# v's rows by SBUF transfers in three groups, the bonus added on VectorE, more buffers and a new order

## The chip, the cores and the metric

One core of a Trainium2 chip runs the kernel. The metric is device time in microseconds (us), as a median over executions. The engines are TensorE (PE: matmuls, and PEld: its weight loads), VectorE (DVE), ScalarE (ACT), GpSimd (POOL) and SyncE (SP, which only issues transfers here). They run in parallel, each takes its instructions strictly in order, and they wait for each other on semaphores.

## The reference

Two transformer layers, one behind the other, on 16 sequences of 64 tokens with 256 features, all in float32. The first is self-attention, cross-attention to a context and an MLP, each with a layer norm ahead and a residual behind. The second is an RWKV block: token-shift mixing, the wkv recurrence, a gate, and a channel-mixing FFN. What the change touches is the recurrence, per head of size 8 (32 heads):

```
a   = k_t[..., :, None] * v_t[..., None, :]          # 8 x 8 per head
out = einsum('bhi,bhij->bhj', r_t, u * a + s)        # u * a is the bonus of the present token
s   = a + w_t[..., :, None] * s                      # over 64 tokens
```

followed by a normalisation of `out` over each head's 8 features, a gate and an output projection.

## The kernel before

The 16 sequences go through in 4 groups (`n` = 0 to 3) of 4 sequences, 256 tokens. Each engine has a list of steps, written out in `ORDER` as `name.index.group`; TensorE's entries also name the PSUM banks that a step takes (`claim` waits until the bank's former user has been copied out). The four lists interleave the attention of one group with the RWKV part of the group before it. Group 3's RWKV part comes last and has only leftovers of group 2 beside it.

The RWKV part of a group, step by step. `norm_turn.3` turns the normalised tokens to features (TensorE), `normed.3` copies them out (ScalarE), `shift.0`, `lerp_in` (VectorE), `lora_in` (TensorE), `lora_out` (ScalarE), `mix.0` (TensorE). `mixing` (VectorE) and `mix_add` (GpSimd) make five mixed inputs in the order of `MIX_ORDER`: 1 is for the decay, 0 for k, 2 for v, 3 for r, 4 for the gate. `decay_in`, `decay_tanh`, `decay_out`, `decay_exp` give the decays `dec`; `kvr.0`, `.1`, `.2` are the projections to k, v, r, and `kvr_out` copies them out to `kT`, `vT`, `rT` (features on partitions).

The recurrence keeps row i of a head's 8 x 8 state on its own partition and the column j in eight planes `wkv[:, j]` of 128 x 512 (two halves of the features, four sequences, 64 tokens). For plane j each head needs its v_j on all its 8 partitions. `spread` (L727) does that on TensorE: a 0/1 matrix times 32 rows of `vT`, eight matmuls of 512 columns a group, into two banks at a time. `kv` (L1206, VectorE) multiplies the bank with `kT` and writes the plane one token later; `state_in` (L961, ScalarE) writes the start state to the first token of each sequence; `scan` runs the recurrence along the plane; `prod` multiplies by r. `wkv_sum` (L738, TensorE) adds up each head's partitions, all eight planes into one bank.

The bonus: `rk_product` (GpSimd) k times r, `bonus` (TensorE) sums it with u over each head, `bonus_value` (VectorE) multiplies by v, and `wkv_bonus` (L751) adds it into the sums' bank with a matmul by the identity. `heads_out` (L968, ScalarE) copies that bank out. `heads_turn` (TensorE) turns it to tokens and takes the mean off, `square`, `head_sums`, 13 `newton` steps and `head_norm` normalise, `y_turn`, `y_out`, `gated` and `wkv_out` lead to `wkv_residual`, and the FFN (`norm_stats.4` to `finish`) and a store end the group.

`warm` steps (L549) are matmuls of 512 columns that nobody reads. Five stand at the start, twelve more are set between the steps from group 1's end on. SP (from L450) issues the loads at the start, then in a loop `load(n + 2)`, `load_ctx(n + 1)` and the store of group n - 1; each waits on SP until its buffer is free or its data are there. `x_mid`, the residual between the layers, and the statistics of the two RWKV layer norms have one buffer for all groups.

Of the kernel before, what the change touches and what calls it, by code (L numbers as in the profile page):

```python
# [71 lines left out]
MIX_ORDER = [1, 0, 2, 3, 4]  # L72
# [10 lines left out]
    weigh.3.1 key.1.1:0 probs_turn.4.0:5 attended_turn.0.1:2 weigh.4.0:56 probs_turn.5.0:4 probs_turn.6.0:7
    attention_out.0.1:3 probs_turn.7.0:7 weigh.5.0 weigh.6.0 weigh.7.0 attended_turn.1.0:5 norm_turn.1.1:6
    attention_out.1.0:7 query.1.1:6 value.1.1:0 norm_turn.2.0:6 scores.1.1:7534 scores_rest.1.1 mlp_up.0.0:2 mlp_up.1.0:5
    mlp_up.2.0:7 mlp_down.0.0:4 mlp_up.3.0:5 mlp_down.1.0 mlp_down.2.0 mlp_down.3.0 probs_turn.4.1:5 probs_turn.5.1:0
    probs_turn.6.1:7 weigh.4.1:54 norm_turn.0.2:0 probs_turn.7.1:7 weigh.5.1 norm_turn.3.0:3 weigh.6.1 weigh.7.1 query.0.2:0
# [5 lines left out]
    weigh.0.2:76 weigh.1.2 weigh.2.2 weigh.3.2 value.1.2:0 attended_turn.0.2:7 norm_turn.4.0:6 attention_out.0.2:4
    norm_turn.3.1:6 ffn_key.0.0:7 ffn_gate.0.0:6 lora_in.0.1:4 norm_turn.1.2:7 mix.0.1:6352 query.1.2:7 ffn_value.0.0:6
    scores.1.2:2753 scores_rest.1.2 kvr.0.1:4 norm_turn.0.3:7 kvr.1.1:2 decay_in.0.1:4 spread.0.1:25 decay_out.0.1:4
    spread.1.1:30 probs_turn.4.2:2 kvr.2.1:4 weigh.4.2:02 probs_turn.5.2:7 spread.2.1:35 mix.4.1:7 probs_turn.6.2:6
    probs_turn.7.2:1 weigh.5.2 weigh.6.2 weigh.7.2 value.0.3:4 attended_turn.1.2:2 query.0.3:0 attention_out.1.2:7
    bonus.0.1:3 gate_in.0.1:0 wkv_sum.0.1:7 wkv_sum.1.1 spread.3.1:53 norm_turn.2.2:2 key.0.3:1 mlp_up.0.2:2 wkv_sum.2.1
    wkv_bonus.0.1 mlp_up.1.2:4 wkv_sum.3.1 scores.0.3:2135 scores_rest.0.3 mlp_up.2.2:6 heads_turn.0.1:1 mlp_down.0.2:4
    mlp_down.1.2 mlp_up.3.2:6 probs_turn.0.3:2 key.1.3:7 y_turn.0.1:3 mlp_down.2.2 probs_turn.1.3:0 wkv_out.0.1:3  # L100
    mlp_down.3.2 probs_turn.2.3:3 probs_turn.3.3:0 weigh.0.3:65 weigh.1.3 weigh.2.3 weigh.3.3 norm_turn.4.1:0 value.1.3:3
    attended_turn.0.3:0 norm_turn.3.2:5 warm.5.0:6 attention_out.0.3:0 ffn_key.0.1:5 lora_in.0.2:0 norm_turn.1.3:6
    mix.0.2:0741 query.1.3:2 decay_in.0.2:7 scores.1.3:2405 scores_rest.1.3 kvr.0.2:7 warm.6.0:4 kvr.1.2:0 decay_out.0.2:4
    spread.0.2:05 spread.1.2:72 warm.7.0:3 kvr.2.2:0 probs_turn.4.3:5 ffn_gate.0.1:3 bonus.0.2:7 probs_turn.5.3:5
    probs_turn.6.3:0 weigh.4.3:34 weigh.5.3 probs_turn.7.3:0 warm.8.0:5 weigh.6.3 weigh.7.3 spread.2.2:50 mix.4.2:2
    attended_turn.1.3:4 spread.3.2:31 attention_out.1.3:2 warm.9.0:3 ffn_value.0.1:0 gate_in.0.2:3 warm.10.0:0
    norm_turn.2.3:2 wkv_sum.0.2:0 wkv_sum.1.2 mlp_up.0.3:2 wkv_sum.2.2 mlp_up.1.3:1 wkv_bonus.0.2 wkv_sum.3.2 mlp_up.2.3:1
# [11 lines left out]
    probs_out.5.0 probs_exp.7.0 probs_out.6.0 probs_out.7.0 attended.1.0 normed.1.1 key_out.1.1 query_out.1.1 normed.2.0
    gelu.0.0 gelu.1.0 probs_exp.4.1 gelu.2.0 value_out.1.1 gelu.3.0 probs_exp.5.1 state_in.0.0 probs_exp.6.1 probs_exp.7.1  # L120
    probs_out.4.1 probs_out.5.1 probs_out.6.1 probs_out.7.1 normed.0.2 normed.3.0 lora_out.0.0 attended.1.1 decay_tanh.0.0
    state_in.1.0 kvr_out.0.0 state_in.2.0 query_out.0.2 kvr_out.1.0 decay_exp.0.0 kvr_out.2.0 normed.2.1 gelu.0.1
    value_out.0.2 state_in.3.0 gelu.1.1 key_out.0.2 gelu.2.1 gelu.3.1 heads_out.0.0 state_in.0.1 square.0.0 probs_exp.0.2
    key_out.1.2 state_in.1.1 probs_exp.1.2 gate_tanh.0.0 state_in.2.1 y_out.0.0 probs_out.0.2 probs_out.1.2 state_in.3.1
    probs_exp.2.2 probs_exp.3.2 probs_out.2.2 probs_out.3.2 attended.0.2 normed.4.0 normed.3.1 ffn_tanh.0.0 ffn_square.0.0
    lora_out.0.1 normed.1.2 query_out.1.2 kvr_out.0.1 value_out.1.2 kvr_out.1.1 probs_exp.4.2 decay_tanh.0.1 decay_exp.0.1
    probs_out.4.2 probs_exp.5.2 normed.0.3 probs_out.5.2 probs_exp.6.2 probs_exp.7.2 probs_out.6.2 probs_out.7.2 kvr_out.2.1
    attended.1.2 query_out.0.3 gate_tanh.0.1 normed.2.2 key_out.0.3 value_out.0.3 gelu.0.2 heads_out.0.1 gelu.1.2 square.0.1
    gelu.2.2 probs_exp.0.3 probs_out.0.3 probs_exp.1.3 y_out.0.1 gelu.3.2 probs_exp.2.3 probs_exp.3.3 probs_out.1.3
    probs_out.2.3 probs_out.3.3 key_out.1.3 state_in.0.2 normed.4.1 attended.0.3 normed.3.2 lora_out.0.2 normed.1.3  # L130
    ffn_square.0.1 query_out.1.3 state_in.1.2 decay_tanh.0.2 kvr_out.0.2 probs_exp.4.3 kvr_out.1.2 value_out.1.3
    decay_exp.0.2 state_in.2.2 probs_exp.5.3 kvr_out.2.2 probs_out.4.3 probs_exp.6.3 probs_exp.7.3 ffn_tanh.0.1
    probs_out.5.3 probs_out.6.3 probs_out.7.3 attended.1.3 normed.2.3 gate_tanh.0.2 state_in.3.2 gelu.0.3 state_in.0.3
# [1339 lines left out]
```

## Time and profile before

| | |
|---|---|
| median of 3 runs | 362.28 us (361.56 to 362.49) |
| the profiled execution's own time | 361.42 us |
| its span, first to last instruction | 359.6 us |
| busy: TensorE | 320.2 us (89%) |
| busy: VectorE | 260.9 us (73%) |
| busy: ScalarE | 161.3 us (45%) |
| busy: GpSimd | 107.8 us (30%) |
| mean granted TensorE clock | 0.975 |

The busy time of an engine is the time in which it executes an instruction; waits on semaphores are not in it. A float32 matmul leaves two records in the trace, so the count of records is twice that of the matmuls. The granted clock is a share of full speed; its two levels are 1.0 (2.4 GHz) and 0.5 (1.2 GHz), and a mean over a stretch lies between. A share over the whole span mixes the crowded middle with the thin end; the tables by stage below keep them apart.

### The profile page before, as it was taken

Reading aid. Unit: us, or ns where it says so; the run is one execution under the profiler, and the core shown is the slowest. Engines: PE = TensorE matmul, PEld = TensorE weight load, DVE = VectorE, ACT = ScalarE, POOL = GpSimd, SP = SyncE. Lnnn points to the kernel's source line nnn. Section 1 sums busy time; section 2 is a strip of 40 time slices with the busy share of each in tenths; the row PEclk is TensorE's granted clock in tenths of the full one; section 3 lists DMA queues with packets and bytes.
Section 4 is the critical chain, followed back from the end, with each engine's and each line's share of the span. In section 5 each row is a group of like instructions: output and inputs, shape, how many; then the busy total and the mean of one; then the engine's idle time right before and its main releaser. Section 6 shows DMA issues by size and latency. Waiting matters only on the chain. (4 is left out here: it accounts for less than half of the span.)

```text
span 359.6 us, 6369 instructions
## 1 busy us (share of the span) xinstructions
PE 320.2 (89%) x2410; PEld 233.5 (65%) x2410; DVE 260.9 (73%) x543; ACT 161.3 (45%) x329; POOL 107.8 (30%) x105
## 2 busy tenths in 40 slices
...
GB/s 212 201 290 184 187 2 0 31 3 0 3 0 0 2 3 0 3 0 60 2 0 0 2 1 3 2 0 2 3 29 0 0 2 0 0 1 31 0 0 30
DMA packets 6222, 11.58 MB, mean 32 GB/s; under 512 B 1840, under 2 KB 5168, under 8 KB 5680
## 3 DMA queue, kind: packets, MB, share of 16 engines
...
## 5 line engine op out<-in xcount | busy, mean ns | idle before, releaser
L523 PE MATMUL bank<-hT,W 128*128 128x256 f32 x224 | 52.9, 384 | 2.5 <-ACT hT L839 2.3
L523 PEld LDWEIGHTS bank<-hT,W 128*128 128x128 f32 x224 | 41.4, 190 | 12.4 <-ACT hT L839 4.8
L1225 DVE TENSOR_TENSOR_SCAN wkv<-dec,wkv 128x512 f32<-128x512 f32 x32 | 38.4, 1216 | 0.2
L1371 POOL TENSOR_TENSOR probs<-probs,mask1b 128x512 f32<-128x512 f32 x16 | 21.4, 1358 | 54.9 <-DVE probs L1101 54.9
L1386 POOL TENSOR_TENSOR xm<-xm,xe 128x512 f32<-128x512 f32 x20 | 24.0, 1220 | 41.3 <-DVE xm L1191 41.3
L523 PE MATMUL bank<-xm,W 128*128 128x256 f32 (+1 forms) x144 | 34.9, 386 | 1.6 <-POOL xm L1386 0.8
L523 PEld LDWEIGHTS bank<-xm,W 128*128 128x128 f32 (+1 forms) x144 | 25.4, 184 | 10.7 <-issue 3.9
L1101 DVE TENSOR_TENSOR probs<-bank,mask 128x512 f32<-128x512 f32 x32 | 20.5, 684 | 13.5 <-issue 7.9
L523 PE MATMUL bank<-W,hidden 128*128 128x256 f32 x128 | 29.4, 379 | 0.0
L1106 DVE TENSOR_REDUCE row_max<-probs 128x8 f32<-128x512 f32 x32 | 21.7, 678 | 8.6 <-POOL probs L1371 8.5
L1215 DVE TENSOR_TENSOR wkv<-bank,kT 128x504 f32<-128x504 f32 x32 | 20.7, 671 | 9.9 <-issue 6.0
L523 PEld LDWEIGHTS bank<-W,hidden 128*128 128x128 f32 x128 | 23.9, 190 | 3.5 <-issue 0.5
L1112 DVE TENSOR_TENSOR probs<-probs,row_max 128x512 f32<-128x512 f32 x32 | 26.0, 826 | 0.3
L1371 POOL TENSOR_TENSOR probs<-probs,mask2b 128x512 f32<-128x512 f32 x16 | 22.4, 1421 | 6.8 <-DVE probs L1101 6.8
L1347 POOL TENSOR_TENSOR rstd<-var_eps,minus_half 128x2 f32<-128x2 f32 x8 | 5.6, 696 | 59.9 <-DVE var_eps L1070 59.9
L1191 DVE SCALAR_TENSOR_TENSOR xm<-bank,V,sx 128x256 f32<-128x256 f32 x40 | 16.5, 476 | 9.3 <-PE bank L523 9.3
L890 ACT ACTIVATE probs<-probs 128x512 f32<-128x512 f32 x32 | 19.7, 630 | 7.8 <-DVE probs L1112 7.6
L1232 DVE TENSOR_TENSOR wkv<-wkv,rT 128x512 f32<-128x512 f32 x32 | 21.3, 690 | 1.2 <-ACT rT L953 1.1
L895 ACT ACTIVATE probs<-bank 128x512 f32<-128x512 f32 x32 | 18.0, 597 | 9.0 <-PE bank L621 8.7
L530 PE MATMUL bank<-C,xn 128*128 128x128 f32 x80 | 13.1, 287 | 8.7 <-DVE xn L1089 7.0
L530 PEld LDWEIGHTS bank<-C,xn 128*128 128x128 f32 x80 | 9.2, 144 | 16.8 <-DVE xn L1089 15.0
L871 ACT ACTIVATE k_bd<-bank,key_bias,C 128x256 f32<-128x256 f32 x32 | 15.5, 570 | 9.3 <-PE bank L523 8.6
...
## 6 DMA issues: line engine op xcount, KB each, us to landing
W<-weights_dram SPq DMA_DIRECT2D x1, 2048.0 KB, 8.4
W<-weights_dram SPq DMA_DIRECT2D x2, 1024.0 KB, 5.0
...
x_in<-x_in_dram SPq DMA_DIRECT2D x4, 256.0 KB, 4.1
ctx_in<-ctxT_dram SPq DMA_DIRECT2D x4, 256.0 KB, 4.8
out_dram<-result SPq DMA_DIRECT2D x4, 256.0 KB, 2.1
...
```

The costliest lines, as they stand in the source:

```text
L523: return nc.tensor.matmul(o, lhsT, rhs, start=start, stop=stop, **kw)
L530: last = nc.tensor.transpose(ps[:, h, t * P:(t + 1) * P], src[:, t, h * P:(h + 1) * P], ident)
L890: A(probs[:, n % 2, i % RG], probs[:, n % 2, i % RG], ACT.Exp).then_inc(s_exped[n % 2], 1)
L895: A(probs[:, n % 2, i % RG].rearrange("p c k -> p (c k)"), bank(f"probsT{i}", n), ACT.Copy).then_inc(s_pt_ev[n % 2], 1)
L1101: v.tensor_tensor(pr, ps, mask_of(a, n, mask1, mask2), ALU.mult).then_inc(s_masked[n % 2], 1)
L1106: v.tensor_reduce(row_max[:, n % 2, r, :], probs[:, n % 2, r], AX_X, ALU.max).then_inc(s_maxed[n % 2], 1)
L1112: v.tensor_tensor(probs[:, n % 2, r], probs[:, n % 2, r], row_max[:, n % 2, r, :].unsqueeze(2).broadcast_to([P, 8, SEQ]), ALU.subtract).th ...
L1215: v.tensor_tensor(wkv[:, j, :, 1:], vb[:, :, 0:SEQ - 1], tokens(kT[:, :, :])[:, :, 0:SEQ - 1], ALU.mult).then_inc(s_kv, 1)
L1225: v.tensor_tensor_scan(line, dec[:, :, :].rearrange("p c t -> p (c t)"), line, 0.0, ALU.mult, ALU.add).then_inc(s_scanned, 1)
L1232: v.tensor_tensor(wkv[:, j, :, :], wkv[:, j, :, :], tokens(rT[:, :, :]), ALU.mult).then_inc(s_prod, 1)
L1371: g.tensor_tensor(pr, pr, mask_of(a, n, mask1b, mask2b), ALU.add).then_inc(s_biased[n % 2], 1)
L1386: g.tensor_tensor(tokens(xm[:, f]), tokens(xm[:, f]), xe[:, 0, :, 1:], ALU.add).then_inc(s_mix_done, 1)
```

## The change

For groups 0 to 2 (`BY_DMA` = 3) SP issues eight SBUF-to-SBUF transfers a group as soon as v is copied out. Each reads 16 rows of `vT`, every row eight times, and writes one plane `wkv[:, j]` from its second element on; `kv` then multiplies in place, and `state_in` waits for the transfers, as they also write the first token of each sequence. Group 3 keeps `spread` on TensorE. `heads_out` is an add on VectorE of the sums' bank and the bonus; `wkv_bonus` is gone. The twelve later `warm` steps are gone. `MIX_ORDER` is now v, decay, k, r, gate, and `kvr.0`, `.1` are v and k. `kT`, `vT`, `rT`, `rk` and the columns of a plane are laid out tile by tile. `x_mid` has two buffers, and the two RWKV layer norms have statistics, `xn` and semaphores of their own. All four lists are new; the steps in them are the same but for those named. Helpers such as `tiles(n)`, `old(n)` and `feat` allow a group to be cut in halves, but `HALVED` is empty: `old(n)` is `n`, `tiles(n)` both tiles. Of the lists the diff below shows TensorE's around group 0's `kvr` and in the tail, ScalarE's in group 0 and VectorE's in groups 0 and 3.

```diff
-WARM_FIRST, WARM = 5, 17
+WARM_FIRST, WARM = 5, 5
+BY_DMA = GROUPS - 1
-MIX_ORDER = [1, 0, 2, 3, 4]
+MIX_ORDER = [2, 1, 0, 3, 4]
...
-    lora_in.0.0:3 attended_turn.1.1:4 mix.0.0:5726 attention_out.1.1:4 decay_in.0.0:7 kvr.0.0:4 kvr.1.0:6 decay_out.0.0:0
-    spread.0.0:64 spread.1.0:72 kvr.2.0:0 key.0.2:6 norm_turn.2.1:7 spread.2.0:20 spread.3.0:45 bonus.0.0:7 value.0.2:2
+    mix.0.0:3621 attention_out.1.1:7 kvr.0.0:6 decay_in.0.0:2 kvr.1.0:6 decay_out.0.0:4 kvr.2.0:6 norm_turn.2.1:4 key.0.2:2
+    mlp_up.0.1:4 bonus.0.0:6 value.0.2:1 mlp_up.1.1:4 mlp_up.2.1:2 mlp_up.3.1:1 scores.0.2:2467 scores_rest.0.2
...
-    heads_turn.0.2:0 mlp_up.3.3:2 warm.11.0:1 mlp_down.0.3:7 mlp_down.1.3 y_turn.0.2:0 mlp_down.2.3 wkv_out.0.2:0
-    mlp_down.3.3 warm.12.0:0 norm_turn.4.2:0 warm.13.0:7 norm_turn.3.3:7 ffn_key.0.2:0 lora_in.0.3:7 mix.0.3:0312
-    ffn_gate.0.2:7 decay_in.0.3:3 kvr.0.3:7 kvr.1.3:3 decay_out.0.3:7 spread.0.3:32 spread.1.3:10 spread.2.3:45 kvr.2.3:2
-    spread.3.3:17 wkv_sum.0.3:1 bonus.0.3:5 ffn_value.0.2:4 wkv_sum.1.3 wkv_sum.2.3 mix.4.3:5 wkv_bonus.0.3 wkv_sum.3.3
-    heads_turn.0.3:5 gate_in.0.3:1 warm.14.0:4 warm.15.0:7 warm.16.0:4 y_turn.0.3:4 wkv_out.0.3:4 norm_turn.4.3:4
+    wkv_sum.2.2 wkv_sum.3.2 mlp_down.0.3:0 heads_turn.0.2:3 mlp_up.3.3:7 mlp_down.1.3 mlp_down.2.3 y_turn.0.2:7 mlp_down.3.3
+    wkv_out.0.2:7 norm_turn.3.3:7 norm_turn.4.2:0 lora_in.0.3:7 mix.0.3:0632 ffn_key.0.2:7 kvr.0.3:6 decay_in.0.3:2
+    kvr.1.3:6 spread.0.3:73 spread.1.3:04 decay_out.0.3:2 spread.2.3:37 kvr.2.3:0 spread.3.3:72 ffn_gate.0.2:3 wkv_sum.0.3:2
+    bonus.0.3:7 wkv_sum.1.3 wkv_sum.2.3 wkv_sum.3.3 mix.4.3:7 heads_turn.0.3:0 gate_in.0.3:7 y_turn.0.3:2 ffn_value.0.2:0
+    wkv_out.0.3:2 norm_turn.4.3:2 ffn_key_last.0.3:20 ffn_gate.0.3:2 ffn_value.0.3:0""",
...
+    query_out.0.2 kvr_out.1.0 decay_exp.0.0 state_in.0.0 normed.2.1 kvr_out.2.0 state_in.1.0 gelu.0.1 key_out.0.2
+    state_in.2.0 value_out.0.2 gelu.1.1 state_in.3.0 gelu.2.1 gelu.3.1 key_out.1.2 square.0.0 probs_exp.0.2 probs_exp.1.2
...
+    mixing.3.0 norm_var.2.1 norm_stats.0.3 norm.2.1 kv.0.0 kv.1.0 scan.0.0 kv.2.0 kv.3.0 scan.1.0 kv.4.0 scan.2.0 prod.0.0
+    scan.3.0 kv.5.0 kv.6.0 bonus_value.0.0 scan.4.0 kv.7.0 scan.5.0 prod.1.0 prod.2.0 prod.3.0 scan.6.0 prod.4.0 scan.7.0
...
+    prod.3.3 prod.4.3 prod.5.3 prod.6.3 prod.7.3 bonus_value.0.3 heads_out.0.3 mixing.4.3 head_sums.0.3 newton.0.3
+    newton.11.3 newton.12.3 head_norm.0.3 gating.0.3 gated.0.3 finish.0.2 wkv_residual.0.3 norm_stats.4.3 norm_moments.4.3
...
-        x_mid = sb("x_mid", P, TT, E)
+        x_mid = sb("x_mid", P, 2, TT, E)
-        xn = sb("xn", P, 3, TT, E)
+        xn = sb("xn", P, 4, TT, E)
-        kT = sb("kT", P, HALF, T)
+        kT = sb("kT", P, TT, HALF, P)
...
+            def spreads(n):
+                sp.wait_ge(s_kvr_ev, 3 * n + 1)
+                for j in range(S2):
+                    if old(n):
+                        sp.wait_ge(s_wkv_mm, S2 * (old(n) - 1) + j + 1)
+                    row = 32 * (j % RJ) + j // RJ * HH
+                    rows_ = in_line(vT, n)[row:row + HH, 0:HALF * width(n) - 1].unsqueeze(1).broadcast_to([HH, S2, HALF * width(n) - 1])
+                    sp.dma_start(lines(wkv[:, j], n)[:, 1:], rows_).then_inc(s_spread[j // SET], 16)
...
-            for n in range(GROUPS):
-                if n + 2 < GROUPS:
-                    load(n + 2)
-                if n + 1 < GROUPS:
-                    load_ctx(n + 1)
-                if n:
+            load(2)
+            load_ctx(1)
+            load(3)
+            load_ctx(2)
+            for n in range(BY_DMA):
+                spreads(n)
+                if n == 0:
+                    load_ctx(3)
+                else:
                     store(n - 1)
-            store(GROUPS - 1)
-            sp.wait_ge(s_out_stored, 16 * GROUPS)
+            for n in range(BY_DMA - 1, len(PARTS)):
+                store(n)
+            sp.wait_ge(s_out_stored, 16 * len(PARTS))
...
-            def wkv_bonus(_, n):
-
-                until(s_bonus_v, n + 1)
-                mm(banks[BANKS["wkv", n][0]][:, :], ident, rk[:, :, :].rearrange("p h t -> p (h t)"), False, True,
-                   skip_group_check=True).then_inc(s_bonus_in, 1)
...
             def state_in(q, n):
 
                 act.wait_ge(s_s_loaded, 2 * 16)
-                if n:
-                    act.wait_ge(s_wkv_mm, S2 * (n - 1) + SET * (q + 1))
-                A(wkv[:, SET * q:SET * (q + 1), :, 0], s0_sb[:, n, SET * q:SET * (q + 1), :], ACT.Copy).then_inc(s_state, 1)
+                if n < BY_DMA:
+                    act.wait_ge(s_spread[q], 16 * SET * (n + 1))
+                elif old(n):
+                    act.wait_ge(s_wkv_mm, S2 * (old(n) - 1) + SET * (q + 1))
...
+                if n < BY_DMA:
+                    dve.wait_ge(s_spread[j // SET], 16 * SET * (n + 1))
+                    v.tensor_tensor(line, line, k, ALU.mult).then_inc(s_kv, 1)
+                else:
+                    dve.wait_ge(s_vb_mm, S2 * by_pe(n) + j + 1)
...
+            def heads_out(_, n):
+
+                dve.wait_ge(s_wkv_mm, S2 * n + S2)
+                dve.wait_ge(s_bonus_v, n + 1)
+                if old(n):
+                    dve.wait_ge(s_yT_mm, old(n))
+                v.tensor_tensor(headsT[:, tiles(n)], by_tiles(bank("wkv", n), n), rk[:, tiles(n)], ALU.add).then_inc(s_heads_ev, 1)
```

## Rows read from the trace of the kernel before

**Rows 1.** Busy time by stage: from:to, length, each engine (instructions), PEclk, DMA, GB/s.
```profile
88.20:152.20 64.00, 60.59 (x419) 45.28 (x418) 53.26 (x117) 28.57 (x63) 17.39 (x17) 1.00 0.01 1
152.20:226.00 73.80, 72.80 (x590) 55.02 (x590) 62.76 (x126) 40.98 (x80) 26.82 (x25) 1.00 0.03 8
226.00:285.70 59.70, 58.21 (x392) 40.43 (x391) 44.51 (x88) 23.46 (x52) 16.68 (x14) 1.00 0.02 5
285.70:359.60 73.90, 49.32 (x197) 29.68 (x195) 44.86 (x92) 14.83 (x28) 10.30 (x10) 0.88 0.02 8
```

**Rows 2.** The same stages, instructions on v's tile alone: PE, PEld, DVE, ACT.
```profile
88.20:152.20 64.00, 2.28 (x16) 0.62 (x16) 0.67 (x1) 0.60 (x1) 1.00 0.01 1
152.20:226.00 73.80, 4.51 (x16) 1.20 (x16) 0.68 (x1) 0.60 (x1) 1.00 0.03 8
226.00:285.70 59.70, 3.40 (x16) 0.91 (x16) 0.67 (x1) 0.60 (x1) 1.00 0.02 5
```

**Rows 3.** Groups of TensorE's instructions, warm and wkv_bonus: busy us, mean ns, idle before.
```profile
L523 PE MATMUL bank<-C 128*128 128x512 f32 x24 | 12.0, 597 | 0.0
L523 PE MATMUL bank<-rk,C 128*128 128x512 f32 x8 | 4.4, 631 | 0.0
```

**Rows 4.** Timeline of TensorE: start, duration; a first and a last filler, wkv_out of group 2.
```profile
221.67 1.02 PE L523 MATMUL bank<-C 128*128 128x512 f32 x2
...
275.38 1.02 PE L523 MATMUL bank<-C 128*128 128x512 f32 x2
...
282.14 1.99 PE L523 MATMUL bank<-W,xk 128*128 128x256 f32 x8
```

**Rows 5.** Groups of VectorE's instructions: prod, kv and the first residual add.
```profile
L1232 DVE TENSOR_TENSOR wkv<-wkv,rT 128x512 f32<-128x512 f32 x32 | 21.3, 690 | 1.2 <-ACT rT L953 1.1
L1215 DVE TENSOR_TENSOR wkv<-bank,kT 128x504 f32<-128x504 f32 x32 | 20.7, 671 | 9.9 <-issue 6.0 <-PE bank L523 3.8
...
L1143 DVE TENSOR_TENSOR x_res<-bank,x_bias 128x512 f32<-128x512 f32 x8 | 5.4, 681 | 5.2 <-PE bank L523 5.2
```

**Rows 6.** Busy time in the three stretches of 15 us where VectorE is fullest.
```profile
105.00:120.00 15.00, 13.40 (x69) 9.83 (x68) 14.86 (x22) 8.95 (x20) 0.44 (x1) 1.00 0.00 0
...
180.00:195.00 15.00, 14.77 (x71) 10.01 (x70) 14.86 (x25) 7.56 (x16) 4.00 (x3) 1.00 0.00 0
...
255.00:270.00 15.00, 14.46 (x66) 9.26 (x66) 14.66 (x25) 4.82 (x11) 3.52 (x3) 1.00 0.05 19
```

**Rows 7.** Transfers: issue to landing; the context load's least, median, most; SP's issue (0.59).
```profile
W<-weights_dram SPq DMA_DIRECT2D x1, 2048.0 KB, 8.4
W<-weights_dram SPq DMA_DIRECT2D x2, 1024.0 KB, 5.0
...
out_dram<-result SPq DMA_DIRECT2D x4, 256.0 KB, 2.1
...
DMA to landing us min/median/max: 3.4/4.8/6.1
...
5.01 0.59 SPq L459 DMA_DIRECT2D ctx_in<-ctxT_dram  x1
```

**Rows 8.** Timeline of the tail: start, duration, instruction, idle time before it.
```profile
305.06 0.60 ACT L953 ACTIVATE vT<-bank 128x512 f32<-128x512 f32 x1 [1.13 <-PE bank L523]
...
307.22 1.86 DVE L1215 TENSOR_TENSOR wkv<-bank,kT 128x504 f32<-128x504 f32 x3 [6.03 <-issue]
...
327.54 0.60 ACT L974 ACTIVATE y_norm<-bank 128x512 f32<-128x512 f32 x1 [16.30 <-PE bank L523]
...
331.62 2.74 PE L523 MATMUL bank<-C 128*128 128x512 f32 x6
...
337.96 3.26 PE L523 MATMUL bank<-W,xk 128*128 128x256 f32 x8 [1.84 <-DVE xk L1283]
```

**Rows 9.** Busy time and granted clock inside group 3's scans.
```profile
312.00:315.00 3.00, 0.00 (x0) 0.00 (x0) 3.00 (x5) 0.00 (x0) 1.57 (x1) 0.94 0.00 0
315.00:321.00 6.00, 4.96 (x11) 2.69 (x12) 6.00 (x8) 0.00 (x0) 0.00 (x0) 0.50 0.00 0
```

More of the change, by code:

```diff
@@ L30 @@
 NEWTON = 13
+HALVED = set()
+PARTS = [(g, t, k) for g in range(GROUPS) for t, k in ([(0, 1), (1, 1)] if g in HALVED else [(0, TT)])]
+LAST = len(PARTS) - 1
+BY_DMA = GROUPS - 1
 EPS = 1e-5
@@ L83 @@
[L83 to L87, printed above, removed]
@@ L93 @@
[L93 to L97, printed above, removed]
@@ L98 @@
[L98 to L107, printed above, removed]
@@ L119 @@
[L119 to L128, printed above, removed]
@@ L129 @@
[L129 to L133, printed above, removed]
@@ L134 @@
-    state_in.1.3 gelu.1.3 heads_out.0.2 state_in.2.3 square.0.2 gelu.2.3 gelu.3.3 y_out.0.2 normed.4.2 normed.3.3
-    ffn_square.0.2 state_in.3.3 lora_out.0.3 ffn_tanh.0.2 decay_tanh.0.3 kvr_out.0.3 kvr_out.1.3 decay_exp.0.3 kvr_out.2.3
-    heads_out.0.3 square.0.3 gate_tanh.0.3 y_out.0.3 normed.4.3 ffn_relu.0.3 ffn_relu.1.3 ffn_tanh.0.3""",
+    scores.0.0:0345 scores_rest.0.0 key.0.1:1 value.0.0:3 query.0.1:5 probs_turn.0.0:3 weigh.0.0:35 probs_turn.1.0:1
+    probs_turn.2.0:4 probs_turn.3.0:0 weigh.1.0 weigh.2.0 weigh.3.0 scores.0.1:0412 scores_rest.0.1 attended_turn.0.0:5
@@ new lines @@
+    mlp_down.2.1 mlp_down.3.1 gate_in.0.0:6 probs_turn.0.2:5 probs_turn.1.2:4 weigh.0.2:52 weigh.1.2 y_turn.0.0:7
+    value.1.2:0 probs_turn.2.2:7 wkv_out.0.0:6 probs_turn.3.2:1 weigh.2.2 weigh.3.2 attended_turn.0.2:5 norm_turn.4.0:2
+    norm_turn.3.1:1 attention_out.0.2:5 ffn_gate.0.0:1 ffn_key.0.0:2 lora_in.0.1:5 norm_turn.1.2:6 mix.0.1:7435 query.1.2:6
+    mix.4.1:1 scores.1.2:3472 scores_rest.1.2 kvr.0.1:1 ffn_value.0.0:4 decay_in.0.1:2 kvr.1.1:1 probs_turn.4.2:2
+    decay_out.0.1:7 kvr.2.1:1 weigh.4.2:72 probs_turn.5.2:4 probs_turn.6.2:0 probs_turn.7.2:4 weigh.5.2 weigh.6.2 weigh.7.2
@@ new lines @@
+    norm_turn.0.3:4 attended_turn.1.2:7 bonus.0.1:4 attention_out.1.2:2 query.0.3:7 key.0.3:2 gate_in.0.1:0 norm_turn.2.2:1
+    value.0.3:3 mlp_up.0.2:4 scores.0.3:7125 scores_rest.0.3 mlp_up.1.2:6 key.1.3:4 wkv_sum.0.1:3 wkv_sum.1.1 wkv_sum.2.1
+    wkv_sum.3.1 mlp_down.0.2:7 heads_turn.0.1:3 mlp_up.2.2:2 mlp_down.1.2 mlp_up.3.2:2 mlp_down.2.2 mlp_down.3.2
+    probs_turn.0.3:2 y_turn.0.1:3 probs_turn.1.3:6 weigh.0.3:27 probs_turn.2.3:0 wkv_out.0.1:3 probs_turn.3.3:5 weigh.1.3
+    weigh.2.3 weigh.3.3 norm_turn.3.2:5 attended_turn.0.3:2 attention_out.0.3:5 lora_in.0.2:2 norm_turn.4.1:5 mix.0.2:7306
@@ new lines @@
+    norm_turn.1.3:5 value.1.3:2 query.1.3:5 scores.1.3:0347 scores_rest.1.3 kvr.0.2:6 decay_in.0.2:3 kvr.1.2:7
+    decay_out.0.2:3 probs_turn.4.3:7 ffn_gate.0.1:2 mix.4.2:3 probs_turn.5.3:7 weigh.4.3:26 weigh.5.3 probs_turn.6.3:7
+    kvr.2.2:4 probs_turn.7.3:7 weigh.6.3 weigh.7.3 ffn_key.0.1:7 attended_turn.1.3:6 bonus.0.2:2 attention_out.1.3:3
+    ffn_value.0.1:7 wkv_sum.0.2:3 gate_in.0.2:6 wkv_sum.1.2 norm_turn.2.3:2 mlp_up.0.3:4 mlp_up.1.3:2 mlp_up.2.3:0
+    wkv_sum.2.2 wkv_sum.3.2 mlp_down.0.3:0 heads_turn.0.2:3 mlp_up.3.3:7 mlp_down.1.3 mlp_down.2.3 y_turn.0.2:7 mlp_down.3.3
@@ new lines @@
+    value_out.1.3 decay_tanh.0.2 probs_exp.4.3 kvr_out.1.2 probs_out.4.3 decay_exp.0.2 probs_exp.5.3 state_in.0.2
+    ffn_tanh.0.1 probs_exp.6.3 probs_out.5.3 probs_out.6.3 state_in.1.2 probs_exp.7.3 state_in.2.2 kvr_out.2.2 probs_out.7.3
+    attended.1.3 ffn_square.0.1 state_in.3.2 normed.2.3 gelu.0.3 gelu.1.3 gate_tanh.0.2 gelu.2.3 square.0.2 gelu.3.3
+    y_out.0.2 state_in.0.3 state_in.1.3 normed.3.3 normed.4.2 lora_out.0.3 state_in.2.3 kvr_out.0.3 ffn_square.0.2
+    state_in.3.3 kvr_out.1.3 decay_tanh.0.3 decay_exp.0.3 ffn_tanh.0.2 kvr_out.2.3 square.0.3 gate_tanh.0.3 y_out.0.3
```

645 lines of the change are left out of this document (359 added, 286 removed).

## The prediction

> **What bounds the kernel now.** I read the shares of the engines first, then cut the span at the start of each group's wkv part (TensorE's `lora_in` at 88.2, 152.2 and 226 us) and at the end of the last `mlp_down` of group 3 (285.7). In the three middle stages TensorE is busy for 60.59 of 64.0, 72.80 of 73.8 and 58.21 of 59.7 us; VectorE for 53.26, 62.76 and 44.51 [rows 1]. So from 88 to 286 us TensorE sets the pace and VectorE is not far behind. After 285.7 only group 3's chain is left, with some leftovers of group 2: TensorE is busy for 49.32 of 73.9 us [rows 1], and the end is set by latency, step after step. A microsecond of TensorE work taken out of the middle can be worth a microsecond; in the tail it is worth nothing unless it stands in the chain.
>
> **The sum is made against the profiled execution**: span 359.6 us, its own time 361.42, so 1.82 around the span. The median of the three runs, 362.28, lies 0.86 above it; I add both at the end.
>
> **What TensorE loses.** (a) The `spread` matmuls of groups 0 to 2: 2.28 + 4.51 + 3.40 = 10.19 us in the three stages [rows 2]. Group 3 keeps its own. (b) `wkv_bonus`: 4.4 us for 8 records, two to a matmul, so 1.1 us a group [rows 3], 3.3 in the middle and one in the tail. (c) The twelve later `warm` matmuls: 12.0 us for 24 records, 1.0 each [rows 3]. Seven lie before 285.7, the first at 221.67, the last at 275.38 [rows 4]: one in the second stage and six in the third. A filler may only cover a wait that stays when it goes. The trace can't tell, so its worth lies between 0 and 7.0 us; I take half, 3.5. (d) `wkv_out.0.2`, 1.99 us just ahead of group 3's last `mlp_down` [rows 4], is now issued behind it: 2.0 us leave the third stage for the tail, where TensorE is idle for 24.6 of 73.9 us.
>
> What is left of TensorE is 60.59 - 2.28 - 1.1 = 57.2, then 72.80 - 4.51 - 1.1 - 0.5 = 66.7, then 58.21 - 3.40 - 1.1 - 3.0 - 2.0 = 48.7 us. VectorE gains one `heads_out` a group, a 512-wide add of PSUM and SBUF: 0.68 us by the residual add [rows 5]. It then needs 53.9, 63.4 and 45.2: 93 to 95% of TensorE's need, so TensorE cannot stay as full as now. For its idle share I take the three stretches where VectorE is fullest (14.86, 14.86 and 14.66 of 15 us): TensorE is still busy for 13.40 + 14.77 + 14.46 = 42.63 of 45 us, 94.7% [rows 6]. The stages become 57.2/0.947 = 60.4, 66.7/0.947 = 70.4 and 48.7/0.947 = 51.4: gains of 3.6, 3.4 and 8.3, together **-15.3 us**. Bounds: with today's idle and whole fillers, 10.19 + 3.3 + 7.0 + 2.0 = -22.5; with the worst of those stretches (13.40 of 15, 89.3%) everywhere, 64.1, 74.7 and 54.5, -4.2.
>
> **The transfers.** Eight transfers of 128 x 511 numbers (256 KB) a group; the pair q is waited for by `kv` on VectorE and by `state_in` on ScalarE. No SBUF-to-SBUF transfer is in the trace. Nearest rows: 2 MB lands in 8.4 us and 1 MB in 5.0, so 0.85 us for each further 256 KB; a 256 KB store takes 2.1 from issue to landing; a 256 KB load 3.4 at the shortest [rows 7]. Issuing costs SP about 0.6 each [rows 7], below any of these. I take 1.5 us a transfer, between the slope and a store that nothing overlaps, plus 2 us ahead of the first: the last pair lands 14 us after v's copy-out. The new order of group 0 needs it at `state_in.3`. Between are on TensorE `decay_in`, `decay_out` and `bonus` (four records each, 1.0), two `kvr`, `key`, two `mlp_up` and `value` (eight records each, 2.0 by the 1.99 of [rows 4]), a turn, and then a `gelu` on ScalarE (I put 1.0 on each of these two, by their size): 17 us. So 3 us to spare, cost 0. Groups 1 and 2 have whole `probs_exp` and `probs_out` runs between and need it no sooner. If it is late, `gelu.2.1`, the next `probs_exp` and the later copies queue behind `state_in` on ScalarE; TensorE then waits for their banks, and VectorE for `kv`.
>
> On SP the order of loads and stores changes: `load_ctx(3)` no longer waits behind group 0's store, and the store waits behind eight issues, some 5 us; its reader, the next `ffn_tanh`, is tens of microseconds later. Cost 0, at worst 5 us on one store that nobody waits for. `kv` reads SBUF in place of PSUM: 671 ns against 690 for `prod`, which reads SBUF alone [rows 5]: 24 x 0.02 = 0.5 us of VectorE time, in the idle share. The double `x_mid`, the separate statistics and four fewer table loads on ScalarE free waits; I credit 0 (at most all of the idle share that I left in the middle, 5.3% of 182.2, or 9.7 us).
>
> **The tail.** In group 3 v is mixed and copied out first, k second. k's copy now ends where v's does, 305.06 + 0.60; the spreads run meanwhile, and `kv` starts at 305.7 instead of 307.22 [rows 8]: -1.5 us. `bonus_value` (0.6) stands behind the last `prod`, beside the last `wkv_sum`: -0.6. The copy at 327.54 (0.60) becomes a VectorE add (0.68): +0.1. The three fillers at 331.62 [rows 8] go, and `ffn_value.0.2` moves from among the `wkv_sum` steps to just ahead of `wkv_out.0.3`. Today TensorE stands still over 312 to 315 us and its granted clock is 0.50 (1.2 of 2.4 GHz) in the next stretch [rows 9]. I expect the same between `gate_in` and `y_turn`; `wkv_out`, which takes 3.26 us at 337.96 [rows 8], then starts later behind a slow `ffn_value`. Between 0 and +3.8 us (eight records at half clock, a little under twice 1.99); I take +1.5. Tail: **-0.5 us**.
>
> **Forecast**: 359.6 - 15.3 - 0.5 = 343.8 span, + 1.82 = 345.6, + 0.86 = 346.5 us. Its own range is 338 (the -22.5, a tail of -2) to 353 (less than half of the middle's gain).
>
> **Rivals.**
> *Transfers late (can end slower).* If transfers of a group do not overlap each other, or share few source rows, each costs X us: the last pair lands at 2 + 8X against a need at 17, and the lateness falls on ScalarE and VectorE in three groups. It eats the 15.8 us at 5.3 us a group, X = 2.5. At X = 3.4, the shortest load of that size with nothing overlapped, lateness is 12.2 a group, 36.6 in all: 383 us if all of it reaches TensorE, 365 if half does. For it: each transfer reads 16 partitions, eight times over. Against: `state_in` and `kv` are spread over the other groups' work, so much lateness finds cover. Chance 0.25, half of it slower than before.
> The Trainium skill, page "SBUF — State Buffer", section "Door 1: The DMA port swizzle", says that a transfer's rate depends on how many of 16 ports its partitions reach, of some 435 GB/s in all. Sixteen neighbouring partitions reach four by its table, so an estimate from that page is 109 GB/s, 2.4 us a transfer, 4.2 us late in each group, and by the sum above 359 us. No run so far shows this.
> *VectorE becomes the bound.* The stages shrink only to the 89.3% worst stretch: -4.2, with the tail 357.6. For it: VectorE at 98% in [rows 6]; against: it is at 75 to 85% over whole stages [rows 1]. Chance 0.15.
> *The clock falls in the middle.* Without fillers and with more idle, TensorE halves its clock as in [rows 9] also before 286. Each time costs about 3 us (6 us at half, 315 to 321 [rows 9]); four times, +12: 358.5. For it: fillers stood only where this threatened; against: the granted clock is 1.00 in all three middle stages, the first of which has no filler [rows 1]. Chance 0.08.
> *The order is the story.* The moves alone gain or lose some microseconds that no row shows; this is in the forecast's range. Forecast 0.52.
>
> **How the numbers follow.** Within 0.3% (1.1 us) is what a measurement of this kernel can't tell from no change. Faster: 0.52 + about half of the late transfers, 0.12, + 0.13 of VectorE + 0.06 of the clock, minus a little for what I can't see in a wholly new order: 0.78. Slower: 0.13 of the late transfers and 0.01 besides, 0.14. The rest, 0.08, is the same. Range 336 to 363: the low end is the -22.5 with a better tail; the high end takes in the VectorE and clock cases and the late transfers up to X = 2.5.
>
> **What would show it.** The changed profile should have no matmul from v's tile before group 3 and none of 512 columns from the bonus tile; TensorE some 26 us less busy with 290 to 296 us; ends of the middle stages some 15 us earlier; a transfer under 2 us on average and no wait of `kv` or the 128x16 state copies on a transfer above 1 us. I am wrong if those waits reach 5 us a group, if VectorE is over 95% busy in the middle with TensorE waiting, or if the granted clock there falls below 1.0.

## The result, and the profile after

The changed kernel takes 367.8 us (366.9 to 370.7) against 362.2 for the kernel before: a ratio of 1.017, 95% interval [1.013, 1.021]. The forecast was 346.5, range 336 to 363, with 0.78 on faster. The direction was wrong, and the time lies outside the range. The profiled execution took 366.94 us, its span is 365.1.

The page first: busy time by engine, then the granted clock in 40 slices of the span.

```profile
PE 309.5 (85%) x2330; PEld 232.7 (64%) x2330; DVE 265.2 (73%) x547; ACT 153.6 (42%) x321; POOL 106.4 (29%) x105
...
PEclk9999999999999999899679999998899978979878
```

TensorE has 80 records fewer than before (2410), but lost only 10.7 us of its 320.2, where 26 were forecast. The second line points to why: dips of the clock in the middle (slices 17, 20, 21, 28, 29, and again from 33), where the kernel before had 9 up to slice 35. The stages between the groups' `lora_in`, the last being the tail (columns as in [rows 1]):

```profile
86.20:154.00 67.80, 59.93 (x401) 45.84 (x401) 53.01 (x117) 27.91 (x59) 17.89 (x17) 0.97 0.24 36
154.00:228.30 74.30, 66.61 (x549) 52.62 (x549) 61.51 (x118) 35.07 (x74) 25.92 (x24) 0.93 0.22 33
228.30:298.90 70.60, 60.10 (x389) 44.17 (x388) 54.67 (x111) 27.55 (x61) 19.18 (x17) 0.93 0.23 34
298.90:365.10 66.20, 44.52 (x176) 27.32 (x176) 41.14 (x77) 12.51 (x25) 7.87 (x8) 0.84 0.02 8
```

Before, the first two took 64.0 and 73.8 us with TensorE idle for 3.4 and 1.0 at a clock of 1.00 [rows 1]. Now they take 67.8 and 74.3, idle 7.9 and 7.7, at 0.97 and 0.93. VectorE is no busier than before (53.0 and 61.5): it didn't become the bound. The third takes 70.6 against 67.8 (226.0 to 293.8, where the prediction cut at 285.7). From group 0's `lora_in` to group 3's it is 212.7 us, against 205.6 before (88.2 to 293.8); the tail 66.2 against 65.8; only the start is 2.0 us shorter. That start isn't the change's: with the same instructions up to there, group 0's `lora_in` begins at 86.2 us in the profiled executions of this kernel and of experiments 2, 5, 7, 10 and 11, and at 87.9 to 88.1 in those of 3, 6 and 8.

The transfers, from the view of v's tile (duration of an issue on SP: least, median, most; landing; who waited, us and times), and SP's timeline (start, duration):

```profile
L554 SPq DMA_DIRECT2D wkv<-vT x24: 549/2044/2658, 95.1 to 253.8; - x24
...
  DVE wkv L1323: 16.5, 7
  ACT wkv L1072: 13.3, 9
...
DMA to landing us min/median/max: 4.7/7.6/8.9
```

```profile
95.10 14.88 SPq L554 DMA_DIRECT2D wkv<-vT  x8
...
165.70 14.79 SPq L554 DMA_DIRECT2D wkv<-vT  x8
180.53 1.43 SPq L545 DMA_DIRECT2D out_dram<-result  x1
```

Each transfer holds SP for 2.04 us, not the 0.6 of [rows 7], and lands 7.6 us after its issue. `kv` and the state copies stood for 16.5 and 13.3 us; the prediction's own mark was 1 us for any one wait. The lines of group 0 are v's copy-out, the first and the last state copy on ScalarE, then the first two `kv` on VectorE:

```profile
94.48 0.60 ACT L1054 ACTIVATE vT<-bank 128x512 f32<-128x512 f32 x1 [4.57 <-PE bank L618]
...
102.53 0.23 ACT L1072 ACTIVATE wkv<-s_sb 128x16 f32<-128x16 f32 x1 [2.50 <-DMA wkv<-vT]
...
115.04 0.23 ACT L1072 ACTIVATE wkv<-s_sb 128x16 f32<-128x16 f32 x1 [1.05 <-DMA wkv<-vT]
```

```profile
102.54 1.27 DVE L1323 TENSOR_TENSOR wkv<-wkv,kT 128x504 f32<-128x504 f32 x2 [3.81 <-DMA wkv<-vT]
```

How such a wait reaches TensorE is seen in group 1, on ScalarE's timeline and then on TensorE's:

```profile
177.87 0.58 ACT L992 ACTIVATE probs<-bank 128x512 f32<-128x512 f32 x1
181.74 0.23 ACT L1072 ACTIVATE wkv<-s_sb 128x16 f32<-128x16 f32 x1 [3.29 <-DMA wkv<-vT]
181.86 0.58 ACT L992 ACTIVATE probs<-bank 128x512 f32<-128x512 f32 x1
```

```profile
178.10 1.95 PE L618 MATMUL bank<-v_bd,probs 128*64 128x34 f32 x32
182.50 1.09 PE L618 MATMUL bank<-v_bd,probs 128*64 128x34 f32 x16 [2.45 <-ACT probs L992]
```

A copy of 0.23 us waits 3.29 us for a transfer; `probs_out` is queued behind it although its own data was ready, and `weigh` on TensorE stands for `probs_out`. Then the clock, in stretches of 3 us:

```profile
171.00:174.00 3.00, 2.12 (x9) 1.45 (x9) 1.02 (x2) 1.24 (x5) 0.00 (x0) 1.00 0.93 125
174.00:177.00 3.00, 1.84 (x24) 1.41 (x24) 3.00 (x5) 2.77 (x6) 0.00 (x0) 0.96 0.87 125
177.00:180.00 3.00, 2.94 (x36) 2.52 (x36) 2.50 (x3) 1.19 (x4) 2.43 (x2) 0.50 0.83 125
180.00:183.00 3.00, 0.55 (x12) 0.51 (x11) 0.95 (x1) 0.70 (x2) 0.41 (x1) 0.50 0.86 144
```

TensorE was busy for 2.12 and 1.84 of two stretches of 3 us, and over the next two its granted clock is 0.50 (1.2 of 2.4 GHz). The DMA engines are 83 to 93% busy and move 125 to 144 GB/s, which points to the data's path and not to SP; experiments 1 and 2 test it.

The tail, `lora_in` of group 3 and lines that answer to [rows 8]:

```profile
298.93 3.92 PE L618 MATMUL bank<-xl,W 128*128 128x256 f32 x8 [0.68 <-DVE xl L1255]
...
309.09 0.60 ACT L1054 ACTIVATE vT<-bank 128x512 f32<-128x512 f32 x1 [5.18 <-PE bank L618]
313.13 3.76 DVE L1329 TENSOR_TENSOR wkv<-bank,kT 128x504 f32<-128x504 f32 x6 [5.03 <-ACT kT L1054]
...
333.36 0.69 DVE L1354 TENSOR_TENSOR y_norm<-bank,rk 128x512 f32<-128x512 f32 x1 [0.58 <-PE bank L618]
...
344.75 1.89 PE L618 MATMUL bank<-W,xk 128*128 128x256 f32 x8
```

`kv` starts 14.2 us after `lora_in` of group 3, against 13.4 before (307.22 - 293.83): the expected 1.5 us isn't there. The first line says why: `lora_in` takes 3.92 us, against 2.11 before (at 293.83), so all that follows is 1.8 us later. Where it takes 2.11 again (experiment 7), k's copy ends 11.9 us after its start, just where v's ended before (11.8), and `kv` starts after 12.4 us, 1.0 earlier than before.

### The profile page after: what moved, and what is told of

It reads as the page before. It is cut to its first block and busy times, and to the rows that moved or that the text cites. A ratio compares the mean times of both kernels' runs of the same rounds, so it can differ in the third digit from the quotient of the medians.

```text
span 365.1 us, 6216 instructions
## 1 busy us (share of the span) xinstructions
PE 309.5 (85%) x2330; PEld 232.7 (64%) x2330; DVE 265.2 (73%) x547; ACT 153.6 (42%) x321; POOL 106.4 (29%) x105
## 5 line engine op out<-in xcount | busy, mean ns | idle before, releaser
L618 PEld LDWEIGHTS bank<-hT,W 128*128 128x128 f32 x224 | 41.4, 190 | 12.9 <-ACT hT L936 6.0
L618 PE MATMUL bank<-xm,W 128*128 128x256 f32 (+1 forms) x144 | 36.9, 402 | 1.7 <-POOL xm L1508 1.7
L618 PEld LDWEIGHTS bank<-xm,W 128*128 128x128 f32 (+1 forms) x144 | 26.2, 192 | 11.8 <-issue 5.1
L1323 DVE TENSOR_TENSOR wkv<-wkv,kT 128x504 f32<-128x504 f32 x24 | 17.1, 724 | 16.5 <-DMA wkv<-vT 16.5
L618 PE MATMUL bank<-v_bd,probs 128*64 128x34 f32 x512 | 21.1, 236 | 6.7 <-ACT probs L992 5.1
L618 PEld LDWEIGHTS bank<-v_bd,probs 128*64 128x64 f32 x512 | 18.7, 147 | 10.6 <-ACT probs L992 6.8
L987 ACT ACTIVATE probs<-probs 128x512 f32<-128x512 f32 x32 | 19.4, 626 | 11.9 <-DVE probs L1219 11.8
L724 PE MATMUL bank<-C,probs 128*128 128x128 f32 x128 | 19.5, 286 | 3.7 <-ACT probs L987 3.7
L968 ACT ACTIVATE k_bd<-bank,key_bias,C 128x256 f32<-128x256 f32 x32 | 15.4, 568 | 15.5 <-issue 10.8
## 6 DMA issues: line engine op xcount, KB each, us to landing
wkv<-vT SPq DMA_DIRECT2D x24, 255.5 KB, 7.6
```

Of the source, the lines that this page charges most:

```text
L618: return nc.tensor.matmul(o, lhsT, rhs, start=start, stop=stop, **kw)
L724: last = nc.tensor.transpose(ps[:, c * P:(c + 1) * P], probs[:, n % 2, i % RG, 2 * c:2 * c + 2, :].rearrange("p c k -> p (c k)"), ident)
L987: A(probs[:, n % 2, i % RG], probs[:, n % 2, i % RG], ACT.Exp).then_inc(s_exped[n % 2], 1)
L1323: v.tensor_tensor(line, line, k, ALU.mult).then_inc(s_kv, 1)
```

## The experiments

Theory: the transfers are late, and nothing else is wrong. Rivals: the new order and the missing fillers cost the time; and, for the transfer itself, the issue or the engines set its rate rather than the 16 source rows.

**1. An eighth of the bytes.**

```diff
-rows_ = in_line(vT, n)[row:row + HH, 0:HALF * width(n) - 1] ...
+rows_ = in_line(vT, n)[row:row + HH, 0:SEQ - 1] ...
```

> The changed kernel, but each transfer carries 63 of its 511 columns (an eighth of the bytes; the remaining columns of wkv hold what was left there, zeros at first, so the output is not the reference's; one GpSimd memset in the first 13 us). Order, waits and number of transfers stay. Theory A (the transfers come too late and nothing else is wrong): the 16.5 us of kv waits and 13.3 us of state_in waits fall below 2 us each, and the time falls to 346 to 353 us, near the prediction. Rival B (the new order, or the fillers that are gone, cost the time whatever the transfers do): 361 to 368 us. On the transfer itself: if the issue by SP is what takes 1.9 us (descriptors), the eight issues still take 14 us; if the data's path is, they take 5 to 6 us.

350.5 us, ratio to before 0.969 [0.966, 0.971]. The list of waits names no transfer of v any more; eight issues take 5.0 to 6.4 us. The theory holds, and issuing by itself isn't what takes 2 us.

**2. The same bytes from all 128 rows.**

```diff
-rows_ = in_line(vT, n)[row:row + HH, ...].unsqueeze(1).broadcast_to([HH, S2, ...])
+rows_ = in_line(vT, n)[:, ...]
```

> The changed kernel, but each transfer reads all 128 rows of vT once, row to row, instead of 16 neighbouring rows eight times each: same bytes, same 128 pieces, same destination; the output is not the reference's. If the 16 source rows limit the rate (a source port), eight transfers no longer take 16 to 20 us but under 12, the issue of eight falls from 14.8 to below 10 us, and the time falls to 350 to 358 us. If the rate is that of the engines or of the issue whatever the source (the loads of weights move at 125 GB/s too), eight take 16 us as before and the time stays at 365 to 369.

350.5 us, 0.966 [0.962, 0.971]. v's tile, and SP:

```profile
L553 SPq DMA_DIRECT2D wkv<-vT x24: 464/607/1437, 95.1 to 233.0; - x24
```

```profile
95.11 6.01 SPq L553 DMA_DIRECT2D wkv<-vT  x8
```

Same bytes, pieces and destinations, yet 0.61 us an issue in place of 2.04, about what an issue costs anyway. Which rows are read was the limit. (The loads of weights don't move at 125 GB/s, as the expectation has it: 2 MB in 8.4 us [rows 7] are 250 GB/s.) When nothing is late, group 0's first two `kv` and its first and last state copy start here:

```profile
98.65 1.27 DVE L1322 TENSOR_TENSOR wkv<-wkv,kT 128x504 f32<-128x504 f32 x2
```

```profile
99.94 0.21 ACT L1071 ACTIVATE wkv<-s_sb 128x16 f32<-128x16 f32 x1
...
109.52 0.23 ACT L1071 ACTIVATE wkv<-s_sb 128x16 f32<-128x16 f32 x1
```

**3. Fillers put back into the changed kernel.** Seventeen `warm` steps in TensorE's order, such as

```diff
-weigh.5.2 weigh.6.2
+weigh.5.2 warm.9.0:5 warm.10.0:6 weigh.6.2
```

> The changed kernel with 17 filler multiplications put back on TensorE, each ahead of a step that waited 0.9 us or longer in the changed kernel's trace (twelve ahead of the last group's wkv_sum, five there and after). If the low clock of the middle (0.50 over 174 to 186, 252 to 261, 295 to 303 us) is a main part of the loss, the clock of the middle is 1.0 again and the time falls to 357 to 363 us. If the holes made by late transfers are what costs, and the clock little, 364 to 369.

365.2 us, 1.007 [1.005, 1.010]. That is 2.6 below the changed kernel, above 357 to 363 and inside the rival's 364 to 369. The transfers are still waited for (16.3 and 12.9 us). In the three stages the mean clock rises from 0.97, 0.93 and 0.93 to 1.00, 0.95 and 0.98, and together they take 212.0 us in place of 212.7; the tail takes 63.2 in place of 66.2. So what the fillers gained came in the tail, and the middle stayed as long as it was. (How much of its loss is waiting and how much the clock that falls in the holes isn't separated.)

**4. The kernel before without its later fillers.**

```diff
-WARM_FIRST, WARM = 5, 17
+WARM_FIRST, WARM = 5, 5
```

> The kernel before, without its twelve later fillers (order and all else as before). The prediction put their going at a gain (3.5 us for the seven of the middle, three more in the tail). If that is right: 355 to 361 us, with the clock of the middle at 1.0. If they hold the clock up and pay for themselves: 363 to 372 us, with stretches at 0.5 in the middle where they stood.

364.1 us, 1.008 [1.004, 1.012]: they pay for themselves. The third stage, up to group 3's `lora_in`, takes 70.6 us here at a mean clock of 0.93. The first line is the same stage of the kernel before, which has eight fillers in it; the others are a stretch of this run and a line of TensorE's timeline in it:

```profile
226.00:293.80 67.80, 63.27 (x411) 43.16 (x409) 51.17 (x107) 25.50 (x56) 18.06 (x16) 1.00 0.01 5
```

```profile
240.00:246.00 6.00, 4.54 (x21) 3.31 (x14) 5.43 (x10) 3.56 (x8) 1.73 (x2) 0.72 0.00 0
```

```profile
241.97 3.40 PE L521 MATMUL bank<-xm,W 128*128 128x256 f32 x8 [1.46 <-DVE wkv L1213]
```

Eight matmuls that take 2.0 us at the full clock take 3.40 here.

**5. Every second row.** Which rows hold v's features is free as long as the constant matrices agree:

```diff
-row = 32 * (j % RJ) + j // RJ * HH
+row = 32 * (j % RJ) + j // RJ
-rows_ = in_line(vT, n)[row:row + HH, ...
+rows_ = in_line(vT, n)[row:row + JJ * HH - 1:JJ, ...
-"Wv": src["Wv"][:, by_j]
+"Wv": src["Wv"][:, by_v]   # by_v: ... .transpose(0, 3, 1, 2)
```

> The changed kernel with v's features placed otherwise: the 16 rows that one transfer reads are every second row of a block of 32, no longer 16 neighbours (v's weights and four constant matrices are permuted to match; instructions, bytes, order and waits are the same). If the rate goes by how far the source rows lie apart, eight transfers take about half of before, 1.0 to 1.2 us each against 2.04, the last pair comes some 10 to 12 us after v's copy-out, the waits on transfers fall below 6 us in all, and the time falls to 350 to 354 us, near the run with all rows (350.5). If the rate goes by the number of source rows (16), or by the eightfold reading of one row: 2.04 us and 365 to 369 us as before.

349.3 us, 0.966 [0.961, 0.970], just below the expected 350 to 354 and with all of the computation done. v's tile (with what the state copies waited: us, times), SP, and what `kv` waited (us, times, longest):

```profile
L554 SPq DMA_DIRECT2D wkv<-vT x24: 549/1037/1346, 95.1 to 236.4; - x24
...
  ACT wkv L1072: 0.7, 1
```

```profile
95.09 8.01 SPq L554 DMA_DIRECT2D wkv<-vT  x8
```

```profile
DVE wkv L1323 <- DMA wkv<-vT: 3.0, 4, 1.1
```

Still 16 rows, each read eight times, and half the time: it is how the rows lie that counts, at the same number of rows and the same eightfold reading. The stages:

```profile
86.20:148.90 62.70, 59.23 (x402) 46.10 (x402) 53.59 (x118) 28.04 (x59) 17.37 (x17) 0.97 0.15 39
148.90:216.60 67.70, 63.58 (x549) 50.04 (x548) 59.28 (x117) 34.73 (x74) 26.00 (x24) 1.00 0.14 36
216.60:281.10 64.50, 56.97 (x389) 41.77 (x388) 54.61 (x111) 27.46 (x61) 19.21 (x17) 0.97 0.15 38
281.10:346.30 65.20, 45.13 (x176) 27.25 (x176) 41.13 (x77) 12.24 (x25) 7.88 (x8) 0.84 0.02 8
```

They are 5.1, 6.6 and 6.1 us shorter than in the changed kernel, the tail 1.0.

The Trainium skill, page "SBUF — State Buffer", section "Door 1: The DMA port swizzle", makes the rate a matter of the ports that the rows reach. Counted by its table, 16 neighbours reach four ports, every second row of 32 eight, all rows sixteen; estimates from that page are 2.4, 1.2 and 0.6 us a transfer. The first two runs agree with the ratio, at a rate 16 to 18% higher: 2.04 and 1.04. The third, 0.61, is no more than an issue takes, so it shows only that the transfer isn't slower.

**6 to 8. Fillers on top.** Nine in the first kernel; fourteen in the second, with five more in the tail:

```diff
-wkv_out.0.3:2 norm_turn.4.3:2 ffn_key_last.0.3:20
+wkv_out.0.3:2 warm.14.0:1 warm.15.0:5 warm.16.0:6 norm_turn.4.3:2 warm.17.0:7 warm.18.0:4 ffn_key_last.0.3:20
```

In the third six instead of three stand ahead of the last group's `wkv_sum`:

```diff
-warm.9.0:1 warm.10.0:5 warm.11.0:6 wkv_sum.0.3:2
+warm.9.0:1 warm.10.0:5 warm.11.0:6 warm.12.0:4 warm.13.0:0 warm.14.0:2 wkv_sum.0.3:2
```

> The kernel with every second row, and nine filler multiplications on TensorE: one ahead of attended_turn of the third batch group's self-attention, three at the norms ahead of the last group, three ahead of the last group's wkv_sum and two ahead of its y_turn. If fillers pay for themselves by the clock (as those of the kernel before did, 1.9 us in all): the clock at 276 to 288 us, 306 to 312 and 318 to 321 is 1.0 in place of 0.5, lora_in of the last group takes 2.1 us instead of 3.9, and the time is 2 to 5 us below the same kernel without them, 346 to 350. If they only take TensorE's time, 350 to 355.

> The kernel with every second row and nine fillers, and five more where TensorE still waits in the tail: three ahead of the last norm's turn (a wait of 3.6 us), two ahead of ffn_key_last (2.8 us), whose products ran at the half clock (3.8 us in place of 2.0). If the clock there is 1.0 with them: 1 to 2 us below the kernel with nine, 345 to 346. If the wait ends before the fillers do: 347 to 349.

> The kernel with every second row and fourteen fillers, and three more ahead of the last group's wkv_sum (six there), where TensorE still waits 3.3 us for VectorE and its clock is 0.50 behind the wait. If they end before the wait does: the wkv_sum, bonus and gate products behind it run at the full clock and 1 to 2.5 us go, 342 to 343 us. If these products stand beside VectorE's scans anyway: 344 as before.

347.0 us, 0.957 [0.954, 0.961]; 344.1 us, 0.951 [0.949, 0.954]; 345.6 us, 0.952 [0.949, 0.955]. The second beats both kernels, and also its own expectation. Group 3's `lora_in` and its `ffn_key_last` on TensorE, first without fillers (experiment 5), then with fourteen:

```profile
281.11 3.73 PE L618 MATMUL bank<-xl,W 128*128 128x256 f32 x8 [0.94 <-DVE xl L1255]
...
334.64 3.78 PE L618 MATMUL bank<-xk,W 128*128 128x256 f32 x8 [2.75 <-DVE xk L1255]
```

```profile
280.52 2.11 PE L619 MATMUL bank<-xl,W 128*128 128x256 f32 x8 [1.13 <-DVE xl L1256]
...
332.44 1.99 PE L619 MATMUL bank<-xk,W 128*128 128x256 f32 x8 [1.04 <-DVE xk L1256]
```

The fillers fill waits for VectorE, and the matmuls behind run at the full clock, 1.6 and 1.8 us shorter; the tail goes from 65.2 to 61.4 us. The third kernel shows where this stops; the same stretch, first with fourteen fillers, then with seventeen:

```profile
300.00:312.00 12.00, 8.67 (x24) 2.77 (x22) 12.00 (x17) 1.08 (x2) 1.27 (x1) 0.72 0.00 0
```

```profile
300.00:312.00 12.00, 9.93 (x32) 4.51 (x32) 12.00 (x15) 1.08 (x2) 1.27 (x1) 1.00 0.00 0
```

The clock rises from 0.72 to 1.00 and nothing is gained: VectorE is busy for all of these 12 us, with the scans that set the pace there. (This stretch lies 1.6 us earlier in the third kernel's tail, whose `lora_in` starts at 282.1 and not at 280.5; the same stretch of the tail, 301.55 to 313.55, shows VectorE just as full at 1.00. From group 0's `lora_in` to the end the two take 255.7 and 255.9 us.)

**9. The bonus part alone, in the kernel before.** `wkv_bonus` goes, and

```diff
-A(headsT[:, :, :], halves(bank("wkv", n)), ACT.Copy)
+v.tensor_tensor(headsT[:, :, :], bank("wkv", n)..., rk[:, :, :], ALU.add)
```

> The kernel before with the bonus part alone: wkv_bonus leaves TensorE (four matrix products of about 1.1 us), and heads_out becomes one VectorE addition from PSUM in place of ScalarE's copy; order, transfers, fillers and buffers as before. The prediction put the middle's three at 1.1 us each and the tail at -0.5. Theory: TensorE sets the middle, so -2.5 to -4 us, 358 to 360. Rival: VectorE's queue (its addition stands behind softmax work of the next group) gives it back, 361 to 364.

363.4 us, 1.003 [1.001, 1.005]: no gain, a loss of about 1 us. From group 0's `lora_in` to group 3's it is 206.2 us against 205.6. The tail of the profiled run is longer, at a lower clock (0.82 against 0.87); why the clock fell there isn't settled.

**10 and 11. The new order without transfers.** All four groups spread on TensorE, PSUM banks dealt out anew:

```diff
-BY_DMA = GROUPS - 1
+BY_DMA = 0
```

> The changed kernel without its transfers: v's rows are spread by TensorE in all four groups, 24 spread matmuls more, set into the new order where kv needs them, with PSUM banks dealt out anew from there on; order, bonus addition and buffers of the change stay, no later fillers. If taking the spreads off TensorE is what the fast transfers gain (the prediction's 10.2 us), this is 10 us or more above the run with every second row: 359 to 366 us. If the new order and the buffers are the gain and the spreads were hidden: 349 to 354.

365.9 us, 1.010 [1.006, 1.014]. Here `kv` waited for my placing of the spreads (us, times, longest):

```profile
DVE wkv L1323 <- PE bank L614: 9.4, 2, 6.2
```

So three spread steps were set earlier, such as

```diff
-probs_turn.7.2:4 spread.1.1:57
+decay_out.0.1:7 spread.1.1:01
```

> The new order without transfers again, with three of the spread steps set earlier: in the run before this one kv waited 3.2 us in the second group and 6.2 us in the third for spreads that stood behind probs_turn steps. If that placing made the time of the run before, 9 us go and it is 356 to 359 us, and the order and buffers of the change are a gain of their own. If TensorE's work sets the time, 362 to 367 as before, and the fast transfers' gain is the spreads' going.

362.6 us, 1.002 [0.999, 1.005], with that wait gone: 9 us of `kv` waits were worth 3.3 by the medians (7.2 between the two profiled executions, from `lora_in` to `lora_in`). Order, buffers, bonus and the going of the later fillers together make no difference that can be measured. From group 0's `lora_in` to group 3's this kernel takes 207.0 us, the one of experiment 5 takes 194.9: the fast transfers are worth 12.1 us there, 13.3 in the whole, against this placing of the spreads; a better one wasn't tried.

## Why the prediction was wrong

**The step that failed is the transfers: "I take 1.5 us a transfer ... 17 us. So 3 us to spare, cost 0".** A transfer takes 2.04 us, not 1.5. The first pair is there 7.4 us after v's copy-out (ended at 95.1; `kv` and the state copy start at 102.5), not 5 (2 + 2 x 1.5); the last at 19.9 (115.0), not 14. And the need comes earlier: with the transfers from all rows, group 0's four state copies run at 99.9, 102.2, 106.8 and 109.5, so the last is wanted at 14.4, not 17 (14.9 and 17.3 in groups 1 and 2). The copies were late by 2.6, 5.1, 4.6 and 5.5 us. The prediction looked at the last pair alone, and `kv` meets the first: it is ready 3.6 us after v's copy-out (98.65), ahead even of the 5 us that the prediction's own figures give. The stages lost 5.1, 6.6 and 6.1 us by it (experiment 5), the fall of the clock in the holes included: next to all of the lateness reached TensorE. "so much lateness finds cover" was wrong: VectorE and ScalarE take their instructions in order, and softmax steps of the next group stand behind `kv` and `state_in`.

**What the rows gave.** No row had a transfer that reads a few rows of SBUF many times. The nearest for one at rest was the load of 3.4 us [rows 7]; 1.5 was taken between the slope of loads already under way (0.85) and a store (2.1). The rival *Transfers late* had the mechanism, the break-even of 5.3 us a group (measured 5.1 to 6.6) and the reason for it, few source rows; it got 0.25.

**TensorE's terms.** The work went as forecast: in experiment 7, at a mean clock of 0.99, TensorE is busy for 307.7 us, about 294 without its fourteen fillers of 1.0 us each (forecast 290 to 296). The changed kernel's 309.5 is the same work at a lower clock. With the transfers in time the middle gains 194.9 - 205.6 = -10.7 us (-10.8 by the prediction's own cut, at the end of group 3's last `mlp_down`), not -15.3. (a) The spreads, 10.19, were worth 12.1 (experiment 11): this term held. The other terms, with the new order and the buffers, came to 207.0 - 205.6 = +1.4 where -5.1 was forecast. (b) The bonus, 1.1 a group, was worth nothing by itself (experiment 9). (c) Half of the fillers of the middle counted as gain, 3.5: the going of all twelve costs 1.9, and the third stage of the profiled execution is 2.8 us longer without them (experiment 4). So they hold the clock (1.00 there, 0.93 without them), as the third rival said, and the rival's ground against it ("the first of which has no filler") doesn't carry over to stages with more idle time. (d) `wkv_out.0.2` wasn't tried by itself.

**The tail** came out at 66.2 against 65.8 us, forecast -0.5. The start of `kv` was rightly seen, -1.0 where -1.5 was forecast, but `lora_in` at the lower clock took 1.8 us ahead of it, a term that the prediction put at nothing. `wkv_out` runs at the full clock (1.89 us against 3.26) behind an `ffn_value` that doesn't (2.86): from `head_norm` (340.40, and 334.72 before) to the end of `wkv_out` it is 6.2 us against 6.5, so the +1.5 did not come either.

**The sum by measured terms**: span 359.6 - 2.0 (the earlier start, which varies and isn't the change's) - 10.7 + 17.8 (lateness, three groups) + 0.4 (tail) = 365.1. It closes by construction, as its terms are differences of the same stages; what it shows is their sizes.
